# Reordered jobs, a reordered opening, and the output product finished by ScalarE and GpSimd in an attention and expert kernel

## The edit

The weights, the first input and the first context are loaded in another order and waited for one by one; the clearing of the key tile moves from before to after the first layernorm. The jobs are listed in another order, with the router logits in two halves and the banks released accordingly. The output product leaves PSUM through ScalarE, scaled, and GpSimd adds the residual, where one VectorE instruction did both. The statistics of both layernorms are taken in halves in several slots, and the second layernorm moves to the following round.

```diff
-LT, LE, LP, LO = 2, 3, 4, 5
+LT, LE, LP, LO = 2, 3, 4, 6
...
-        JOBS = ((0, "xnT", 0, 0), (1, "xnT", 0, 1), (2, "k", 0, 0), (3, "k", 0, 1), (4, "q", 0, 0), (5, "q", 0, 1),
-                (6, "oT", -2, 0), (7, "oT", -2, 1), (8, "v", 0, 0), (9, "wo", -2, 0), (10, "wo", -2, 1), (11, "v", 0, 1),
-                (12, "xlnT", -3, 0), (13, "xlnT", -3, 1), (15, "lg", -3, 0))
-        jobs = [(r, s, kind, r + of, i) for r in range(G + 3) for s, kind, of, i in JOBS if 0 <= r + of < G]
+
+        JOBS = ((0, "k", 0, 0), (1, "xnT", 0, 0), (2, "k", 0, 1), (3, "xnT", 0, 1), (4, "q", 0, 0), (5, "lg", -4, 1),
+                (6, "q", 0, 1), (7, "oT", -2, 0), (8, "v", 0, 0), (9, "oT", -2, 1), (10, "v", 0, 1), (11, "xlnT", -3, 0),
+                (12, "wo", -2, 0), (13, "xlnT", -3, 1), (14, "wo", -2, 1), (15, "lg", -3, 0))
+        jobs = [(r, s, kind, r + of, i) for r in range(G + 4) for s, kind, of, i in JOBS if 0 <= r + of < G]
...
-            sem = {"xnT": xnT_out, "k": k_split, "q": q_split, "oT": oT_out, "v": v32_ready, "wo": x2_ready, "lg": lg_read,
+            sem = {"xnT": xnT_out, "k": k_split, "q": q_split, "oT": oT_out, "v": v32_ready, "wo": wo_out, "lg": lg_read,
                    "xlnT": xlnT_out}[kind]
-            return (sem, g + 1) if kind == "lg" else (sem, g * 2 + i + 1)
+            return sem, g * 2 + i + 1
...
-            for name in WN:
-                sp.dma_start(w[name][:], a[f"w{name}T"].rearrange("(c p) n -> p c n", p=P)).then_inc(w_loaded, 16)
-            sp.dma_start(gateT[:], a["gateT"].rearrange("(c p) n -> p c n", p=P)).then_inc(const_loaded, 16)
+            def load_w(name):
+                sp.dma_start(w[name][:], a[f"w{name}T"].rearrange("(c p) n -> p c n", p=P)).then_inc(w_loaded[name], 16)
+
+
+            sp.dma_start(x_in[:], x_v[0]).then_inc(x_loaded, 16)
+            load_w("k")
+            sp.dma_start(yT[:, 0], y_v[0]).then_inc(y_loaded[0], 16)
+            load_w("q")
             with nc.allow_non_contiguous_dma(reason="bias columns, once"):
                 sp.dma_start(bqk[:, 0, :], a["bq"].rearrange("(c p) -> p c", p=P)).then_inc(const_loaded, 16)
                 sp.dma_start(bqk[:, 1, :], a["bk"].rearrange("(c p) -> p c", p=P)).then_inc(const_loaded, 16)
                 sp.dma_start(bvT[:], a["bv"].rearrange("(c p) -> p c", p=P)).then_inc(const_loaded, 16)
             sp.dma_start(bo[:], a["bo"].partition_broadcast(P)).then_inc(const_loaded, 16)
+            sp.dma_start(gateT[:], a["gateT"].rearrange("(c p) n -> p c n", p=P)).then_inc(const_loaded, 16)
+            load_w("v")
+            load_w("o")
...
+                else:
+                    sp.wait_ge(cleared, half + 1)
...
-                for name, at, tile, split, stored in (("k", 4, kx, k_split, k_stored), ("q", 6, qx, q_split, q_stored)):
-                    if s in (at, at + 1) and 0 <= r < G:
-                        i = s - at
+                for name, at, tile, split, stored in (("k", 2, kx, k_split, k_stored), ("q", 6, qx, q_split, q_stored)):
+                    if s in (at, at + 2) and 0 <= r < G:
+                        i = (s - at) // 2
...
-                if s == 12 and 0 <= r - 2 < G:
-                    sp.wait_ge(x2_ready, (r - 1) * 2)
-                    sp.dma_start(x2_v[r - 2], x2[:]).then_inc(x2_stored, 16)
-                if s == 3 and 0 <= r - 3 < G:
+                if s == 4 and 0 <= r - 3 < G:
+                    sp.wait_ge(x2_ready, (r - 2) * 2)
+                    sp.dma_start(x2_v[r - 3], x2[:]).then_inc(x2_stored, 16)
+                if s == 7 and 0 <= r - 3 < G:
                     sp.wait_ge(xln_ready, (r - 2) * GB)
                     sp.dma_start(xln_v[r - 3], xln[:]).then_inc(xln_stored, 16)
 
-            sp.wait_ge(fixed, 3)
...
-            for i in range(2):
-                nc.gpsimd.memset(kb[i][:].bitcast(F32), 0.0)
...
-            pool.wait_ge(bias_ready, 1)
...
+            def residual(g, i):
+                pool.wait_ge(wo_out, g * 2 + i + 1)
+                pool.wait_ge(xres_biased, (g + 1) * GB)
+                nc.gpsimd.tensor_tensor(x2[:, 2 * i:2 * i + 2, :], x2[:, 2 * i:2 * i + 2, :], x_res[:, 2 * i:2 * i + 2, :],
+                                        ALU.add).then_inc(x2_ready, 1)
...
+                if s == 14 and 0 <= r - 2 < G:
+                    residual(r - 2, 0)
+                if s == 0 and 0 <= r - 3 < G:
+                    residual(r - 3, 1)
+                if s == 3 and 0 <= r - 3 < G:
+                    if r > 3:
+                        pool.wait_ge(xln_stored, (r - 3) * 16)
+                        pool.wait_ge(xlnT_full, (r - 3) * 2)
+                    normalise(x2, xln, 1, r - 3, stats2_ready, rstd2_link, xln_ready)
...
-                if s == 7 and 0 <= r + 1 < G:
+                if s == 10 and 0 <= r + 1 < G:
                     if r >= 0:
                         pool.wait_ge(xnT_full, (r + 1) * 2)
                     normalise(x_in, xn, 0, r + 1, stats_ready, rstd_link, xn_ready)
-                if s in (10, 13) and 0 <= r < G:
-                    i = (s - 10) // 3
+                    if r == -1:
+                        for half in range(2):
+                            nc.gpsimd.memset(kb[half][0:ROWS].bitcast(F32), 0.0).then_inc(cleared, 1)
+                if s in (9, 12) and 0 <= r < G:
+                    i = (s - 9) // 3
...
-                if s == 14 and 0 <= r - 2 < G:
-                    if r > 2:
-                        pool.wait_ge(xln_stored, (r - 2) * 16)
-                        pool.wait_ge(xlnT_full, (r - 2) * 2)
-                    normalise(x2, xln, 1, r - 2, stats2_ready, rstd2_link, xln_ready)
...
-            pe.wait_ge(w_ready, 1)
-            pe.wait_ge(w_loaded, 64)
-            pe.wait_ge(const_loaded, 80)
...
-                    for b in range(GB):
+                    for b in range(2):
+                        t = slice((2 * i + b) * S, (2 * i + b + 1) * S)
                         for ch in range(DC):
-                            end = nc.tensor.matmul(out[:, b * E:(b + 1) * E], xlnT[:, ch, b * S:(b + 1) * S], gateT[:, ch, :],
+                            end = nc.tensor.matmul(out[:, b * E:(b + 1) * E], xlnT[:, ch, t], gateT[:, ch, :],
...
+                if kind == "wo":
+                    act.wait_ge(wo_full, g * 2 + i + 1)
+                    if g and i == 0:
+                        act.wait_ge(x2_stored, g * 16)
+                        act.wait_ge(xln_ready, g * GB)
+                    nc.scalar.activation(x2[:, 2 * i:2 * i + 2, :].rearrange("p b d -> p (b d)"), ps[:], ACT.Copy,
+                                         scale=c["tg"][:, 0:1]).then_inc(wo_out, 1)
...
-            def norm(tile, i, link, ready):
-                chain = Chain(dve, stats_link, link * GB)
-                for b in range(GB):
-                    chain.mark(nc.vector.bn_stats(stats[:, i, b, :], tile[:, b, :]))
-                chain.settle()
+            def stats_of(tile, i, half):
+                for b in (2 * half, 2 * half + 1):
+                    nc.vector.bn_stats(stats[:, i, b, :], tile[:, b, :]).then_inc(stats_link, 1)
+
+            def mean_var(i, link, ready):
...
-                if kind == "wo":
-                    dve.wait_ge(wo_full, g * 2 + i + 1)
-                    dve.wait_ge(xres_biased, (g + 1) * GB)
-                    if g and i == 0:
-                        dve.wait_ge(x2_stored, g * 16)
-                        dve.wait_ge(xln_ready, g * GB)
-                    nc.vector.scalar_tensor_tensor(
-                        out=x2[:, 2 * i:2 * i + 2, :], in0=ps[:].rearrange("p (b d) -> p b d", b=2), scalar=c["tg"][:, 0:1],
-                        in1=x_res[:, 2 * i:2 * i + 2, :], op0=ALU.mult, op1=ALU.add).then_inc(x2_ready, 1)
-                    if i:
-                        dve.wait_ge(x2_ready, (g + 1) * 2)
-                        norm(x2, 1, norm_at[1, g], stats2_ready)
...
+                if s == 15 and 0 <= r - 2 < G:
+                    dve.wait_ge(x2_ready, (r - 2) * 2 + 1)
+                    stats_of(x2, 1, 0)
+                if s == 2 and 0 <= r - 3 < G:
+                    dve.wait_ge(x2_ready, (r - 3) * 2 + 2)
+                    stats_of(x2, 1, 1)
+                    mean_var(1, norm_at[1, r - 3], stats2_ready)
+                if s in (6, 8) and 0 <= r + 1 < G:
                     dve.wait_ge(x_loaded, (r + 2) * 16)
+                    stats_of(x_in, 0, (s - 6) // 2)
+                if s == 9 and 0 <= r + 1 < G:
                     if r >= 0:
                         dve.wait_ge(xn_ready, (r + 1) * GB)
-                    norm(x_in, 0, norm_at[0, r + 1], stats_ready)
-                if s == 2 and r - 4 in (3, 7, 11, 15):
+                    mean_var(0, norm_at[0, r + 1], stats_ready)
+                    if r == -1:
+                        dve.wait_ge(const_loaded, 80)
+                        nc.vector.tensor_scalar(bo[:], bo[:], c["tg"][:, 0:1], None, ALU.mult)
```

(91 more changed lines are left out.)

## What the kernel has to compute

```python
def attn(x, y, mask):                       # 64 sequences of 128 x 256, 16 heads of 16
    q, k, v = x @ Wq.T + bq, y @ Wk.T + bk, y @ Wv.T + bv          # split by head
    score = einsum("bqhd,bkhd->bhqk", q, k) / sqrt(16) + (1 - mask) * -1e9
    return einsum("bhqk,bkhd->bqhd", softmax(score), v) @ Wo.T + bo

x = x + tanh(g_xattn[0]) * attn(layernorm(x), ctx, mask)
x = x + tanh(g_ffn[0]) * ffn(layernorm(x))
# ffn: affinity = softmax(x @ gate_w.T) over 8 experts; each expert takes its 32 best of the
# 128 rows of a sequence, computes silu(x Wg) * (x Wu) @ Wd, and adds them, weighted, in place
```

## Where the time went without the edit

| What | Value |
|---|---|
| time, median of 3 | 1947.2 us (1947.08 to 1949.45) |
| profiled execution, time / span | 1946.38 us / 1944.7 us |
| busy over the span | PE 91%, VectorE 76%, ScalarE 54%, GpSimd 32% |
| one steady stretch of 39 us (564 to 603 us) | PE 36.11, VectorE 37.00, ScalarE 34.12, GpSimd 25.91 us busy; granted clock 0.98 |
| first scores begin / last value product ends | 51.46 us / 681.67 us |
| first instruction of the expert stage | 709.76 us |
| GpSimd, 128x512 subtraction from 128x512 inputs | 1.14 us |
| ScalarE, 128x512 out of PSUM, plain copy | 0.60 us |

### Its profile

How to read it: one execution, slowest core, us unless ns; L and a number is a source line. 1 busy time by engine, 2 the same in 40 slices (tenths; PEclk the granted TensorE clock), 3 DMA queues, 4 the chain that set the end, 5 groups by cost and what they waited for, 6 DMA issues and landing times.

```text
span 1944.7 us, 36469 instructions
## 1 busy us (share of the span) xinstructions
PE 1770.5 (91%) x11912; PEld 1521.8 (78%) x11912; DVE 1475.4 (76%) x4543; ACT 1052.9 (54%) x2216; POOL 627.0 (32%) x773
## 2 busy tenths in 40 slices
PE   2889999999999844999999999999999999999994
PEld 1667777777777733888888888888888888888883
DVE  1899999999999843877766888767878767787654
ACT  1888888888888823444434445434444434443323
POOL 5366665666565422211201222102122101110000
PEclk9999999998999866999999999999999999999996
DMA  5988888888787334444534547435456345464405
GB/s 162 242 247 224 244 230 238 226 241 224 223 245 200 90 123 153 147 141 136 190 109 157 190 162 228 146 114 193 168 171 233 109 145 175 135 212 135 141 23 189
DMA packets 237290, 343.31 MB, mean 177 GB/s; under 512 B 16816, under 2 KB 181808, under 8 KB 235056
## 3 DMA queue, kind: packets, MB, share of 16 engines
q1 hardware_dynamic: 237104, 340.99, 57.0%
HBM read 231.88 MB, written 109.05 MB: 175 GB/s over the span
## 4 chain that ended last, share of the span: by engine, by line
PE 59%; DMA 1%; SPq 1%; POOL 1%; DVE 1%; ACT 0%; issue 0%; DVEq 0%; ACTq 0%
PE e_y L957 6%; PE e_y L956 6%; PE e_y L955 6%; PE e_g L938 6%; PE e_g L939 6%; PE e_g L940 6%; PE e_u L938 6%; PE e_u L940 6%; PE e_u L939 6%; PE e_beside L975 2%; PE e_beside L997 2%; POOL e_xlo L1130 1%; SPq L878 0%; PE e_beside L982 0%; DMA y<-e_cy 0%
## 5 line engine op out<-in xcount | busy, mean ns | idle before, releaser
L1103 ACT ACTIVATE e_hh<-e_g 128x512 f32<-128x512 f32 x256 | 153.1, 598 | 534.5 <-PE e_g L940 534.2
L1280 DVE TENSOR_TENSOR e_hh<-e_u,e_hh 128x512 f32<-128x512 f32 x256 | 176.9, 691 | 285.8 <-PE e_u L940 285.1
L517 ACT ACTIVATE a_prob<-a_negs,a_negmax 128x128 f32<-128x128 f32 x1024 | 326.1, 393 | 74.4 <-DVE a_negmax L595 73.0
L1124 POOL TENSOR_TENSOR e_xr<-e_xf,e_xr 128x256 fp32r<-128x256 f32 x128 | 110.8, 894 | 644.3 <-ACT e_xr L1026 644.3
L956 PE MATMUL e_y<-e_wlo,e_hhi 128*128 128x256 f32 x1024 | 289.7, 283 | 0.0
L957 PE MATMUL e_y<-e_whi,e_hlo 128*128 128x256 f32 x1024 | 289.5, 283 | 0.0
L955 PE MATMUL e_y<-e_whi,e_hhi 128*128 128x256 f32 x1024 | 288.7, 282 | 0.6 <-DVE e_hlo L1286 0.6
L1194 DVE TENSOR_TENSOR e_wlo<-e_stage,e_whi 128x1024 fp32r<-128x1024 f32 x192 | 244.4, 1274 | 4.9 <-ACT e_whi L1020 4.8
L595 DVE CUSTOM_DVE_ANT_0 a_negs<-a_score,a_far 128x128 f32<-128x128 f32 x1024 | 234.6, 286 | 0.3 <-issue 0.3
L1020 ACT ACTIVATE e_whi<-e_stage 128x1024 fp32r<-128x1024 f32 x192 | 202.0, 1053 | 38.9 <-DMA e_stage<-wu 38.9
L938 PE MATMUL e_g<-e_xr,e_whi 128*128 128x512 f32 x512 | 205.0, 400 | 10.9 <-POOL e_xr L1124 10.9
(11 more groups left out here) (139 smaller groups left out, 3643.9 us busy)
## 6 DMA issues: line engine op xcount, KB each, us to landing
e_stage<-wg SPq DMA_DIRECT2D x64, 512.0 KB, 6.3
e_stage<-wu SPq DMA_DIRECT2D x64, 512.0 KB, 5.3
e_stage<-wd SPq DMA_DIRECT2D x64, 512.0 KB, 5.2
k_scratch<-a_kx SPq DMA_DIRECT2D x96, 256.0 KB, 3.3
q_scratch<-a_qx SPq DMA_DIRECT2D x96, 256.0 KB, 3.2
a_qs<-q_scratch SPq DMA_DIRECT2D x64, 384.0 KB, 4.9
a_kb<-k_scratch SPq DMA_DIRECT2D x128, 192.0 KB, 5.2
rows_in<-e_gx SPq DMA_DIRECT2D x16, 1024.0 KB, 3.8
```

What stands on the lines that cost most here:

```text
L517: end = nc.scalar.activation(prob[:, u % 4, h, :], negs[:, u % 2, h, :], ACT.Exp, scale=-1.0, bias=negmax[:, u % 2, h:h + 1])
L1280: nc.vector.tensor_tensor(hh[:, t % 2, :], u_ps[t % 2][:], hh[:, t % 2, :], ALU.mult).then_inc(hh_ready, 1)
```

## Measured

The kernel needs nearly the same time, 0.5% more.

| | before | after |
|---|---|---|
| time, median of 5 | 1947.72 us | 1957.59 us (1955.86 to 1960.21) |
| span of the profiled execution | 1944.7 us | 1955.7 us |
| start of the span to the first scores | 51.46 us | 42.85 us |
| first scores to the end of the last value product | 630.21 us | 643.86 us |
| from there to the first instruction of the expert stage | 28.09 us | 35.88 us |

The changed kernel is slower: 1.005 times the time before, 95% interval 1.0035 to 1.0064. The four stretches of the two spans add up to the 11.0 us between them: 8.6 us less, 13.6 us more, 7.8 us more, 1.8 us less.

What follows compares the result with a forecast made beforehand. The prediction took VectorE to bound the steady attention rounds, TensorE close behind. From 1947.2 us it took 16 us for the rounds and 11 for the opening, added 6.5 for the end: 1926.7, predicted as 1927 us, from 1915 to 1939.

Steps and rivals of the forecast that it cites:

- both have room: Steady attention rounds: ScalarE can take 1.2 us a round more and GpSimd 2.3 us, moved off VectorE.
- The premise that VectorE's work bounds a round: Steady attention rounds: VectorE, busy 37.0 of 39 us, sets the round, with TensorE close behind at 36.1 us.
- the term: Steady rounds: of 24 us taken off VectorE over 16 rounds, 1.0 us a round comes through, 16 us less.
- counter case: Steady rounds: reads hold two PSUM banks, TensorE waits 1.5 us a round, 24 us: 1951 us; slower at all given 0.05.
- The opening: Before the first scores: input asked for earlier, 7.5 us, and keys projected before the layernorm, 3 us: 11 us less.
- The end: End of attention: group 14's second layernorm before the last divide, and the residual addition in the last chain: 6.5 us more.

## Afterwards

### Why the prediction was wrong

**The main cause of the measured outcome.** The change makes VectorE wait in the last slot of every round for an instruction that GpSimd reaches too late. GpSimd goes through its work in order. In the round looked at it stood 6.5 us for a transpose of TensorE's, and then had 4.8 us of first layernorm and 3.6 us of value splitting just ahead of the residual addition; the scaled product was there at 274.7 us, the addition began at 281.7 us, and VectorE stood from 279.2 to 283.0 us with the maxima of the next units behind it. That is 48.2 us of waits in 542 us, some 3.5 us a round. Two independent cures show it: with the one addition put ahead of the splitting the kernel took 1913.1 us, and with the statistics that wait for it moved three slots later 1918.6 us, against 1957.6 us for the change as it is and 1949.7 us before. Neither removes work. Unit by unit, the kernel with the addition ahead of the splitting takes the times of the changed one within 0.1 us in fifteen of a round's sixteen units (medians), and 2.3 us in place of 6.1 us in the last.

**The failed step.** The prediction said that GpSimd and ScalarE "both have room" for the moved work, by busy time per round, and took VectorE's shorter list for a gain of 1.0 us a round, 16 us. The sizes of the moved work were nearly right (2.5 us a round on GpSimd where 2.3 us was forecast, 1.4 us on ScalarE where 1.2 us was). But room on average says nothing of when, within the round, an instruction is reached. The rounds took 13.6 us more in place of 16 us less, an error of 30 us, nearly the whole miss. The diff had what was needed: a wait of VectorE in slot 15 on work that GpSimd has in slot 14, behind two blocks of about 5 and 4 us.

**The premise that VectorE's work bounds a round.** It was read from 37.0 us busy of 39 us. With the stall away, putting the product back on VectorE, 1.5 us a round, changed the time by nothing that can be told from zero (1911.4 us with the product on VectorE, 1913.1 us with it on ScalarE and GpSimd). That takes the work off the other two engines as well, so it prices the move as a whole, which is what the term was for. The granted clock hides a little of it: in rounds at full clock the medians are 37.2 us and 36.8 us. So the term was not only hidden by the stall: in the new order with halved statistics it was at most about 0.4 us a round, not 1.0. In the old order it is not settled. There the product moved off VectorE took 1988.0 us, but at a lower clock and with the statistics in another slot.

**The order of jobs**, to which the prediction gave nothing and in its strongest counter case a loss, seems to be a gain: with the addition ahead of the splitting, going back to the old order cost 23 us (1935.9 us against 1913.1 us). What it works through is only partly known, and part of the 23 us need not be the old order's. The test put the second half of the router logits one slot behind its transposes, where TensorE waits 1.1 us a round for them, 13.7 us in 542 us; neither the kernel before nor the changed one has that wait. The mean granted clock over 542 us fell from 0.98 to 0.94 with the old order; 4% of 542 us is 22 us, so, as an upper bound, the clock could account for nearly all of it. The halved statistics and the later second layernorm were never run alone, and the rest of the gain over the kernel before is theirs, the opening's, or both.

**The opening** was forecast at 11 us less and gave 8.6 us. The first half was right, transposes 7.7 us earlier (7.5 forecast). Another 3 us (the two together, 10.5 us, were taken as 11) were to come from projecting the keys early; 0.9 us did. TensorE ran the first of them at 0.94 us for each product of 128x512 (3.75 us for four, against 4.32 us for eight in the kernel before), and the second key half still stood between the two transposes.

**The end** was forecast at 6.5 us more and took 7.8 us more, by the mechanism named: group 14's second layernorm on GpSimd ahead of the last divide. Moving it behind the divide gave nothing (1959.5 us), because the new order has TensorE wait for that same layernorm before the last output product. So the cost belongs to the pair, the layernorm a round later and its transposes ahead of the output product.

**The counter case** of 1951 us, TensorE held up at its jobs by the banks, came nearer to the time than the forecast, by luck: the trace doesn't bear its reason out. TensorE's only wait at its jobs for another engine's result, from 98 to 650 us, is 10.6 us in all, before the first query projection of each round, and it is for that projection's input and not for a bank: in one round ScalarE finished the transposed layernorm at 253.70 us and the projection began at 253.85 us, while the bank had been read at 252.36 us.

### What to carry to other kernels

Before moving work to an engine with idle time, read that engine's own timeline up to the point where the work would stand, its own waits included: what counts is when it gets there and who stands still meanwhile, not its busy share. Where a critical engine waits on a less busy one, put that one's instruction ahead of long blocks that nobody waits for; here one line's place was worth 44 us. A busy share of 95% (37.0 of 39 us here) didn't prove that taking work off would shorten a round: take the work away or give it back, without touching the waits, to see.

### What the runs showed of the hardware

The granted TensorE clock went with more time than the work that was shifted. With the product moved off VectorE in the old order, the mean over 542 us was 0.90, against 0.97 before, and the kernel took 1988.0 us against 1947.9 us, although VectorE waits only 1.6 us for the moved additions. Seven per cent of 542 us is 38 us: as an upper bound, the clock could account for most of the 40 us. Within that kernel a round took 39.0 and 39.1 us where it was granted 0.97 and 0.98, 41.7 us at 0.91 and 45.7 us at 0.84. Other waits grew as well (TensorE's for the maxima from 20.8 to 42.8 us), and whether they lowered the clock or came of it is open. The clock is at one of two levels, 2.4 or 1.2 GHz. In that kernel it fell to the lower one in nearly every round, mostly for 7 to 10 us. One fall, seen in TensorE's timeline:

```profile
289.78 0.36 PE L448 MATMUL a_o_ps<-a_v,a_pT 128*128 128x49 bf16 x8
292.24 0.47 PE L426 MATMUL a_score<-a_kb,a_qs 96*128 96x256 f32 x2 [2.10 <-DVE a_negmax L611]
...
296.47 0.77 PE L426 MATMUL a_score<-a_kb,a_qs 96*128 96x256 f32 x2
```

TensorE had stood still for 2.1 us and then worked for about 2 us; from 294 us on the same products of scores take 0.77 us for a pair, not 0.47 us. The kernel before has gaps of 2.0 us too, and fell in only about every other round, so a gap of this size doesn't decide it, and what does was not found.

GpSimd took 1.26 us for the residual addition of 128x512, where VectorE took 0.75 us to scale and add the same block. The Trainium skill, "Trainium Architecture — The Big Picture", section "The five engines, in one table", lists streaming elementwise work as what GpSimd is not for, at half VectorE's speed. The trace agrees in direction, at 1.7 times the time, for a block that VectorE read from PSUM and also scaled.
